# Streaming seven instead of eight rows for the 3x3 taps that meet the zero row at an image's top or bottom

## The edit

For taps of the upper row of the 3x3 window (`di == 0`) in block 0, and of the lower row (`di == 2`) in block 6, the first or the last of the eight streamed rows is the plane's zero row. The matmul now reads the seven other rows (399 columns) and adds into the matching columns of PSUM. The taps are put in another order, so that the first matmul, which starts the accumulation, and the last, which ends it, are of the middle row of the window and cover all 456 columns in every block. The number of matmuls and the weights they load stay.

```diff
+        CONV_TAPS = (3, 0, 1, 2, 6, 7, 8, 4, 5)
+
+        def inside(b, k):
+
+            di = k // 3
+            return slice(WP if (b, di) == (0, 0) else 0, WIDE - WP if (b, di) == (NB - 1, 2) else WIDE)
+
...
-            tile_order = [(t, k, h) for t in range(KT) for k in range(TAPS) for h in range(2)]
+            tile_order = [(t, k, h) for t in range(KT) for k in CONV_TAPS for h in range(2)]
             conv_order = [(o, t, k, h) for o in range(KT) for t, k, h in tile_order]
...
-                    ins = pe.matmul(PS[:, CONV + o, 0:WIDE], CW[:, t, k, P * o:P * (o + 1)], HL[:, h, t, tap_of(b, k)],
+                    rows = inside(b, k)
+                    ins = pe.matmul(PS[:, CONV + o, rows], CW[:, t, k, P * o:P * (o + 1)], HL[:, h, t, tap_of(b, k)][:, rows],
                                     start=first, stop=last)
```

## The program it belongs to

```python
def reference(x, w1, bn_gamma, bn_beta, bn_mean, bn_var, w2, b2, weights):
    # x: (16, 256, 56, 56) f32; _gn: group norm, 32 groups
    # layer 0: weights of a 3x3 window for every pixel and group of 16 channels
    x = x + _L0_conv_ref(_gn(x), w1, bn_gamma, bn_beta, bn_mean, bn_var, w2, b2)
    # layer 1: 3x3 convolution, 256 -> 256 channels, padding 1, weights scale * sign(w)
    x = x + _L1_conv_ref(_gn(x), weights)
    return x

def _L0_conv_ref(x, w1, bn_gamma, bn_beta, bn_mean, bn_var, w2, b2):
    t = jnp.einsum('bchw,oc->bohw', x, w1)
    scale = bn_gamma / jnp.sqrt(bn_var + BN_EPS)
    t = jax.nn.relu(t * scale + (bn_beta - bn_mean * scale))
    weight = jnp.einsum('bchw,oc->bohw', t, w2) + b2         # 9 taps x 16 groups
    patches = the nine shifted copies of x, zero padded
    return (weight * patches).sum(over the nine taps)

def _L1_conv_ref(x, weights):
    scale = mean(abs(w)) of each output channel
    return conv(x, scale * sign(w), strides 1, padding 1)
```

## Where the time went without the edit

| | before |
|---|---|
| time, median of 3 (lowest, highest) | 2127.07 us (2125.91, 2128.99) |
| profiled execution, its time / its span | 2127.5 us / 2125.7 us |
| granted TensorE clock, mean | 0.996 |
| TensorE matmuls busy | 2057.0 us, 97% |
| TensorE weight loads busy | 979.8 us, 46% |
| VectorE busy | 1833.5 us, 86% |
| GpSimd busy | 1659.5 us, 78% |
| ScalarE busy | 1224.7 us, 58% |
| taps, L972: matmuls / busy / mean | 7560 / 1562.1 us / 356 ns |
| TensorE idle just before L972, of it until VectorE's L737 | 5.6 us, 4.5 us |

### One profiled run, no edit

How to read it: one execution, slowest core, us unless ns; L and a number is a source line. 1 busy time by engine, 2 the same in 40 slices (tenths; PEclk the granted TensorE clock), 3 DMA queues, 4 the chain that set the end, 5 groups by cost and what they waited for, 6 DMA issues and landing times.

```text
span 2125.7 us, 31869 instructions
## 1 busy us (share of the span) xinstructions
PE 2057.0 (97%) x10284; PEld 979.8 (46%) x10284; DVE 1833.5 (86%) x2028; ACT 1224.7 (58%) x2001; POOL 1659.5 (78%) x789
## 2 busy tenths in 40 slices
PE   4779999999999999999999999999999999999999
PEld 2334444444444444444444444444444444444455
DVE  6988888888888888898888888888888888889866
ACT  6657465665656557565565646556565665644431
POOL 4767888788887888888788888888888788888861
PEclk9989999999999999999999999999999999999999
DMA  4100202002020200202002020200202001000011
GB/s 175 61 1 18 87 27 86 19 27 89 27 88 27 86 30 27 87 27 87 26 21 87 27 89 27 87 27 27 89 27 87 27 34 75 32 22 23 27 44 53
DMA packets 36154, 108.06 MB, mean 51 GB/s; under 512 B 2960, under 2 KB 30704, under 8 KB 31984
## 3 DMA queue, kind: packets, MB, share of 16 engines
q1 hardware_dynamic: 35952, 105.62, 12.9%
HBM read 54.23 MB, written 51.38 MB: 50 GB/s over the span
## 4 chain that ended last, share of the span: by engine, by line
PE 82%; DVE 8%; issue 5%; ACT 4%; DMA 0%; SPq 0%; DVEq 0%; ACTq 0%; POOL 0%; POOLq 0%
PE PS L972 61%; PE PS L929 7%; PE PS L939 5%; PE PS L954 4%; PE PS L1075 3%; ACT JUNK_X L454 2%; DVE WZ L729 1%; PE PS L997 1%; DVE HL L737 1%; DVE PROD L697 1%; DVE PROD L695 1%; ACT PS L521 1%; DVE PROD L702 1%; ACT WH L510 1%; DVE PROD L699 0%
## 5 line engine op out<-in xcount | busy, mean ns | idle before, releaser
L972 PE MATMUL PS<-HL,CW 128*128 128x456 f16 x7560 | 1562.1, 356 | 5.6 <-DVE HL L737 4.5
L425 POOL TENSOR_TENSOR X<-X,PROD 128x912 f32<-128x912 f32 x618 | 1311.5, 2122 | 119.8 <-DVE PROD L697 49.7
L972 PEld LDWEIGHTS PS<-HL,CW 128*128 128x128 f16 x7560 | 714.6, 97 | 757.0 <-issue 97.2
L510 ACT ACTIVATE WH<-PS,B,MASK 96x456 f16<-96x456 f32 x336 | 243.7, 725 | 334.6 <-PE PS L939 327.8
L454 ACT ACTIVATE JUNK_X<-X 128x784 f16<-128x784 f32 (+1 forms) x464 | 410.9, 888 | 10.5 <-POOL X L425 10.5
L425 POOL TENSOR_TENSOR X<-PROD 128x912 f32<-128x912 f32 x103 | 219.1, 2128 | 213.7 <-DVE PROD L695 213.7
L695 DVE TENSOR_TENSOR PROD<-PS,XN 128x2736 f32<-128x2736 f32 x112 | 336.5, 3004 | 49.2 <-PE PS L954 46.3
L702 DVE TENSOR_TENSOR PROD<-PS,XN 128x1824 f32<-128x1824 f32 x112 | 230.3, 2057 | 84.6 <-PE PS L954 62.4
L499 ACT ACTIVATE T<-PS,BNF 128x456 f16<-128x456 f32 x112 | 81.9, 731 | 360.6 <-PE PS L929 360.6
L697 DVE TENSOR_TENSOR PROD<-PS,XN 128x1824 f32<-128x1824 f32 x112 | 230.0, 2053 | 44.8 <-PE PS L954 30.4
L729 DVE SCALAR_TENSOR_TENSOR WZ<-PS,B,WH 96x456 f16<-96x456 f32 x336 | 228.5, 680 | 22.3 <-ACT WH L510 21.7
(11 more groups left out here) (79 smaller groups left out, 1045.2 us busy)
## 6 DMA issues: line engine op xcount, KB each, us to landing
out_dram<-X SPq DMA_DIRECT2D x111, 448.0 KB, 2.9
X<-x_dram SPq DMA_DIRECT2D x30, 1568.0 KB, 9.7
X<-x_dram SPq DMA_DIRECT2D x4, 784.0 KB, 6.4
X<-conv_w_dram SPq DMA_DIRECT2D x1, 2304.0 KB, 11.8
out_dram<-X SPq DMA_DIRECT2D x2, 224.0 KB, 1.9
X<-w2t_dram SPq DMA_DIRECT2D x1, 144.0 KB, 7.3
W<-w1t_dram SPq DMA_DIRECT2D x1, 128.0 KB, 7.8
SEL<-sel_dram SPq DMA_DIRECT2D x1, 72.0 KB, 6.7
```

The costliest lines, as they stand in the source:

```text
L425: pool.tensor_tensor(acc, PROD[:, 0, :, :] if i == 1 else acc, PROD[:, k, :, :], ALU.add).then_inc(added, 2 if i == 1 else 1)
L510: act.activation(WH[:, buf, :], PS[0:TPT * WROWS, WTILE, 0:WIDE], ACT.Identity, bias=B2[:, 2, i:i + 1], scale=MASK[:, :]).then_inc(high_re ...
L972: ins = pe.matmul(PS[:, CONV + o, 0:WIDE], CW[:, t, k, P * o:P * (o + 1)], HL[:, h, t, tap_of(b, k)], start=first, stop=last)
```

## A guess before measuring

TensorE was taken to bound most of the steady state, but not where half the change acts. Savings of 4.3 us in first-block steps and 0.5 us in the tail, 4.8 us off 2127.07, gave 2122.2 us, range 2117.0 to 2125.5.

## On the chip

About level: a run takes 0.23% less time than it did.

| | before | after |
|---|---|---|
| median of 14 runs each (lowest, highest), us | 2128.28 (2125.91, 2129.82) | 2122.49 (2119.79, 2127.6) |
| ratio, 95% interval | | 0.9977 [0.9969, 0.9985] |
| profiled execution, time / span, us | 2127.5 / 2125.7 | 2127.51 / 2125.7 |
| granted TensorE clock of that execution | 0.996 | 0.991 |
| taps, busy, us | 1562.1 | 1545.2 |

By the ratio the kernel is 0.23% faster, 4.9 us (the two medians lie 5.8 us apart), though TensorE's taps are 16.9 us less busy. The profiled execution of after happens to be one of its two slowest (the runs with a mean clock of 0.998 took 2119.79 and 2120.06 us, the two with 0.991 took 2127.51 and 2127.6 us). Its span equals that of before, so the comparison has to be made stage by stage.

What follows compares the result with a forecast made beforehand.

Steps and rivals of the forecast that it cites:

- What a short tap saves: In each TensorE matmul on an outer row of the window, dropping 57 of 456 columns was to save 0.024 us.
- Step 1, last block: In the step convolving an image's last block, 0 of 0.58 us kept, since VectorE sets that step's end.
- Step 2, first block: In the step convolving an image's first block, 0.29 of 0.58 us kept per image, 4.3 us over fifteen images.
- The step that missed: The first-block step of the last image, counted like the other fourteen at 0.29 us kept.
- Tail: The last block of image 14, convolved at the kernel's end without other work between, was to add 0.5 us.
- The sum: Over the whole kernel, 4.8 us off 2127.07 us, giving about 2122.2 us.
- The rival: In first-block steps, another releaser behind the weight tile keeps ScalarE's run from moving: about 2125 us; no chance given.

## Looking back

### Why the prediction was right, and where it was off

The main cause of the outcome: the change takes 17 us off TensorE (720 matmuls, 0.0237 us each; the taps' busy time fell by 16.9 us), and some 5 us off the kernel (5.1 us in the traces; medians 2128.28 and 2122.49 us, ratio 0.9977 [0.9969, 0.9985]), because in the steps that convolve an image's last block (step 1) VectorE ends last, and in those that convolve its first block (step 2) an unbroken run of ScalarE holds the end of VectorE's work. With the work of both engines in these two steps cut down, without and with the change, the change was worth 0.56 + 0.57 us an image and 16.8 us in all by the spans.

- **What a short tap saves.** Forecast: 0.024 us each, from 18 taps in 3.64 us. Right: 24 of them made step 2 shorter by 0.57 us once nothing held it, 0.0237 us each. The Trainium skill, TensorE: Matmul & The Clock Gate, section Back-to-back issue gap, gives N / 2.4 + 2.5 ns from one matmul of N columns to the next at the full clock, for a matmul by itself; by it, as an estimate, 57 columns are 0.0238 us, and the trace agrees with that (0.57 / 24 = 0.0237 us). For a sustained stream the same section gives about 131 ns at 512 columns; the trace does not agree with that, with 193 ns a tap of 456 columns (18 taps in 3.64 us, the last one's 0.356 us taken off).
- **Step 1, last block.** Forecast: nothing, because VectorE's extra work there (the affine of the second norm, four low halves) sets the end. Right: with the last block's taps changed alone, the starts of the steps moved by no more than 0.02 us within an image, and TensorE's wait at the broadcast that opens step 2 grew from 0.23 to 0.65 us. VectorE worked through the 17.7 us from the step's broadcast to its last product with one wait of 0.21 us; that it is VectorE and not ScalarE is read from this, as the test that freed step 1 cut the work of both. The forecast also laid the next wait of the taps, 0.35 us for a low half, on VectorE's work; there VectorE itself had stood 1.22 us for the end of ScalarE's run of step 1. That did not touch the sum.
- **Step 2, first block.** Forecast: half of 0.58 us, because only 12 of the 24 short taps stand before the weight tile that starts ScalarE's unbroken run, and the run's end releases VectorE's last products, for which the next broadcast waits. Right for all images but the last: 0.28 us each. When four of the activations in that run, which sum the next image's pieces, were shortened to 112 of 784 columns, the gain became 0.57 us, while the same cut without the change made no measurable difference (ratio 0.9996 [0.9987, 1.0006]).
- **The step that missed.** The forecast counted 0.29 us in step 2 for all fifteen images. The last one kept 0.58 us: no image follows it, so ScalarE has no next image's pieces to sum there and its run lasts 3.2 us (1951.08 to 1954.29 in the trace of before) instead of 6.6 us. The fifteen gains of step 2 add up to 4.5 us and not 4.3.
- **Tail.** Forecast 0.5 us, measured 0.56 us: the 100 taps at its start take 18.91 instead of 19.46 us.
- **The sum.** Forecast 4.8 us, in the traces 5.1 us; the medians of 14 runs differ by 5.8 us, and the ratio's interval, 3.2 to 6.6 us when applied to 2128.28 us, holds all three. The run times alone cannot tell 4.8 from 5.8 us.
- **The rival** had ScalarE's run in step 2 not move at all, because of another releaser behind the weight tile that starts it. It fell: the run came 0.28 us earlier after the step's start (8.36 us instead of 8.64 us).

### What to carry to other kernels

An engine that is 97% busy is not the limit of every stage. Price a saving stage by stage: find what the next wait of that engine stands for at the stage's end, go back from there to the last thing that the engine itself released, and count only the savings ahead of that point. Where a saving is half lost, the one instruction run that holds the rest is the next thing to shorten; here that made 2122 us into 2117 us in a test, and relief of both steps brought 2090 us (with results left out, so these are bounds and not kernels).

To judge a change of 0.2%, lay the same repeated mark of both traces side by side: within an image the steps' starts agreed to 0.02 us, where whole runs scattered by 8 us. Count only the steps that should change, since between images the distance can jump (by up to 0.56 us here).

### What the runs showed of the hardware

TensorE's clock in the first 100 us varies between executions of the same instructions, and it is worth as much as the whole change. Both profiled kernels issue the same work there. Windows of before and of after, in this order (busy us of PE, PEld, DVE, ACT and POOL, then the granted clock, the DMA share and GB/s):

```profile
35.00:60.00 25.00, 20.72 (x67) 8.91 (x67) 23.30 (x18) 18.91 (x35) 16.94 (x9) 1.00 0.00 1
```

```profile
35.00:60.00 25.00, 21.78 (x56) 9.25 (x54) 18.92 (x16) 17.24 (x32) 14.07 (x7) 0.80 0.00 1
```

The timelines show where, first before, then after: the same eight matmuls, each time behind a wait of about 2 us. They take 3.22 us before and 4.92 us after, 1.7 of the 5.2 us.

```profile
35.01 0.56 PE L939 MATMUL PS<-T,W 128*96 128x456 f16 x2 [1.84 <-DVE WZ L729]
35.41 3.22 PE L997 MATMUL PS<-PROD,X 128*128 128x456 f32 x8
```

```profile
34.16 0.56 PE L947 MATMUL PS<-T,W 128*96 128x456 f16 x2 [2.03 <-DVE WZ L737]
34.55 4.92 PE L1006 MATMUL PS<-PROD,X 128*128 128x456 f32 x8
```

A mean clock of 0.80 is a stretch partly at 1.2 and partly at 2.4 GHz. Such stretches go along with the 5.2 us by which the profiled execution of after is behind that of before ahead of the first convolution, and the spans of after by run roughly follow the clock, from 2118.0 us at 0.998 to 2125.8 us at 0.991. That the change has a part in this is not shown: nothing of it has run by then, the kernel with the first block's taps alone had 1.00 in the same window, and the kernel without the change but with four shortened activations had 0.80 there, as after. The Trainium skill, TensorE: Matmul & The Clock Gate, section What's actually happening, says that how many matmuls run at the low clock differs from run to run of the same kernel; the runs agree, with 0.991 to 0.998 over 14 executions.

A smaller thing: between images the distance of the marks jumps now and then, most often at the start of every second image, where a pass of the two-image loop begins: by up to 0.32 us between before and after, and once by 0.56 us with the first block's taps alone. Between before and after the jumps cancelled to 0.1 us over the kernel. What sets it was not looked into.
